# Queries in a stage of their own, scores in TensorE's row halves, five of eight units turned by DMA

### What does this kernel compute?

```python
Q = _conv(x, Wq, 1)
K = _conv(x, Wk, r)                      # r = 2
V = _conv(x, Wv, r)
...
attn = jnp.einsum('bhnd,bhmd->bhnm', Qh, Kh) * scale + bias
attn = jax.nn.softmax(attn, axis=-1)
out = jnp.einsum('bhnm,bhmd->bhnd', attn, Vh)
...
p = _conv(out, Wproj, 1)
mu = p.mean(axis=(0, 2, 3), keepdims=True)
var = p.var(axis=(0, 2, 3), keepdims=True)
p = (p - mu) * jax.lax.rsqrt(var + EPS)
p = p * bn_gamma[None, :, None, None] + bn_beta[None, :, None, None]
y = x + p
yt = y.transpose(0, 2, 3, 1)             # then normalized over channels
```

### What was edited?

The queries of all chunks are computed in a stage of their own between the first and the attention stage, and written to memory in two parts. The attention stage keeps the keys and values of one image for all four pairs and loads them once per image. A head's scores use three matmuls per 512 keys on its 64 rows (the product of the two low parts is no longer computed); the second half of one unit's keys alternates with the first half of the next unit's, which is the other head's, in the other row half. Three double banks of PSUM hold scores instead of two. Units 0, 1, 3, 4 and 6 of a pair are turned by DMA, units 2, 5 and 7 by TensorE, through the banks that also hold the product with the values and the projection. GpSimd splits units 0, 3 and 6 and the attention output; ScalarE and VectorE split units 1 and 4.

```diff
-    k_scr = nc.dram_tensor("k_scr", (B, NH, 2, DK, NR), F32, kind="Internal").ap()
+    k_scr = nc.dram_tensor("k_scr", (B, CT, P, 2, NR), F32, kind="Internal").ap()
+    q_scr = nc.dram_tensor("q_scr", (B * NCH, CT, P, 2, CH), F32, kind="Internal").ap()
...
+        queries(nc, x_chunks, wq, q_scr, B, C, CT, CH, NCH, DK)
+        attention(nc, wp, ident, stats, k_scr, v_scr, f_scr, q_scr, p_scr,
                   B, C, CT, NR, MT, CH, NCH, DK)
...
-        k_dst = k_scr.rearrange("b (ct hh) s d (t m) -> b s hh t d ct m", hh=2, m=P)
+        k_dst = k_scr.rearrange("b ct p s (t m) -> b s t p ct m", m=P)
...
-                                for hh in range(2):
-                                    act.dma_start(k_dst[b, part, hh, u * 2 + j],
-                                                  src[hh * DK:(hh + 1) * DK, :, :].bitcast(F32)
-                                                  ).then_inc(k_stored, 16)
+                                act.dma_start(k_dst[b, part, u * 2 + j], src[:, :, :].bitcast(F32)
+                                              ).then_inc(k_stored, 16)
...
+def queries(nc, x_chunks, wq, q_scr, B, C, CT, CH, NCH, DK):
...
+                    if there(t + 2, CHUNKS):
+                        sp.wait_ge(x_lo_done, CT * t + CT)
+                        sp.dma_start(x_in[:, j], x_chunks[(t + 2) // NCH, (t + 2) % NCH]).then_inc(x_landed[j], 16)
+                    for p in range(CT):
+                        sp.wait_ge(q_lo_done, CT * t + p + 1)
+                        sp.dma_start(q_scr[t, p], q_sb[:, p].bitcast(F32)).then_inc(q_stored[p], 16)
...
+            @block.tensor
+            def _(pe):
+                def step(t, j, u):
+                    for p in range(CT):
+                        wait(pe, q_lo_done, CT * (t - 1) + p + 1)
+                        for ct in range(CT):
+                            if p == 0:
+                                pe.wait_ge(x_lo_done, CT * t + ct + 1)
+                                if isinstance(t, int) and t == 0:
+                                    pe.wait_ge(w_lo_done, ct + 1)
+                            for n, (w, a) in enumerate(((wq_hi, x_hi), (wq_lo, x_hi), (wq_hi, x_lo))):
+                                mm = nc.tensor.matmul(q_ps[p][:, :], w[:, ct, p * P:(p + 1) * P], a[:, j, ct, :],
+                                                      start=(ct == 0 and n == 0), stop=(ct == CT - 1 and n == 2))
+                        mm.then_inc(q_sum, 1)
+                run(pe, step)
...
+                def q_high(t):
+                    for p in range(CT):
+                        act.wait_ge(q_sum, CT * t + p + 1)
+                        wait(act, q_stored[p], 16 * t)
+                        nc.scalar.mul(q_sb[:, p, 0, :], q_ps[p][:, :], SCALE).then_inc(q_hi_done, 1)
...
+    SLOTS, GROUP = 3, 3
+    HM = MT // 2
+    MOVED = {0: 0, 1: 1, 3: 2, 4: 3, 6: 4}
+    NM = len(MOVED)
+    POOLED = {0: 0, 3: 1, 6: 2}
+    TURNED = {2: 0, 7: 0, 5: 1}
+    assert PU == 2 * NT and CT == 4 and (CHUNKS - 2) % GROUP == 0 and GROUP == SLOTS
...
+        k_sb = sb("k_sb", [P, CP, 2, NR], F32R)
+        v_sb = sb("v_sb", [P, CP, MT, 2, P], F16)
...
+        def place(p, k, half=None):
+
+            mt = slice(None) if half is None else slice(half * HM, (half + 1) * HM)
+            return slice(None), p % 2, k % 2, mt, slice(k // 2 * P, (k // 2 + 1) * P)
+
+        def probs_at(p, k):
+            return t_probs[:, TURNED[k]] if k in TURNED else probs[:, (NM * p + MOVED[k]) % 2]
...
+        def slot(phase, p, k):
+            return s_ps[(PU * (CP * phase + p) + k) % SLOTS]
...
+                def q_load(c, p):
+                    sp.dma_start(q_in[:, p % 2].bitcast(F32), q_scr[c, p]).then_inc(q_landed[p % 2], 16)
+
+                def k_load(b, p):
+                    sp.dma_start(k_sb[:, p].bitcast(F32), k_scr[b, p]).then_inc(k_landed[p], 16)
+
+                def v_load(b, p):
+                    sp.dma_start(v_sb[:, p], v_scr[b, p]).then_inc(v_landed[p], 16)
+                    sp.dma_start(f_sb[:, p, :], f_scr[b]).then_inc(v_landed[p], 16)
...
+                        if there(pair - 1, PAIRS) and there(pair + 3, PAIRS):
+                            kc, kp = (c, CP - 1) if p == 0 else (c + 1, p - 1)
+                            if (first if p == 0 else last):
+                                k_load(kc // NCH, kp)
+                            else:
+                                sp.sem_inc(k_landed[kp], 16)
...
+                def half_scores(c, p, k, phase, m, n):
+                    hh, nt = k % 2, k // 2
+                    own = slice(hh * DK, (hh + 1) * DK)
+                    q_part, k_part = ((0, 0), (0, 1), (1, 0))[n]
+                    return nc.tensor.matmul(slot(phase, p, k)[:, m * CH:(m + 1) * CH],
+                                            q_in[own, p % 2, q_part, nt * P:(nt + 1) * P],
+                                            k_sb[own, p, k_part, m * CH:(m + 1) * CH],
+                                            start=(n == 0), stop=(n == 2))
+
+                def scores(c, p, k, phase):
+                    unit = PU * (CP * c + p) + k
+                    begins, ends = there(unit, UNITS), there(unit - 1, UNITS)
+                    if begins and k == 0:
+                        pe.wait_ge(k_landed[p], 16 * c + 16)
+                        pe.wait_ge(q_landed[p % 2], 16 * (CP // 2 * c + p // 2) + 16)
+                    if begins:
+                        wait(pe, exp_done, unit - SLOTS + 1)
+                    for n in range(3):
+                        if ends:
+                            if k:
+                                mm = half_scores(c, p, k - 1, phase, 1, n)
+                            else:
+                                mm = half_scores(*pair_at(c, p, 1), PU - 1, phase if p else phase - 1, 1, n)
+                        if begins:
+                            half_scores(c, p, k, phase, 0, n)
+                        if ends and n == 2:
+                            mm.then_inc(scores_ready, 1)
...
-                def q_half(c, p, half):
-                    for ct in (2 * half, 2 * half + 1):
-                        pe.wait_ge(x_lo_done, CT * c + ct + 1)
-                        for n, (w, a) in enumerate(TERMS):
-                            mm = nc.tensor.matmul(g_ps[:, :], w[:, ct, p * P:(p + 1) * P], a[:, ct, :],
-                                                  start=(ct == 0 and n == 0), stop=(ct == CT - 1 and n == 2))
-                    if half:
-                        mm.then_inc(q_sum, 1)
...
-                    ps = s_ps[k % 2]
-                    for n, q in enumerate((q_x, q_y)):
-                        for m in range(NR // CH):
-                            mm = nc.tensor.matmul(ps[:, m * CH:(m + 1) * CH],
-                                                  q[:, p % 2, hh, nt * P:(nt + 1) * P],
-                                                  k_sb[:, p % 2, hh, m * CH:(m + 1) * CH],
-                                                  start=(n == 0), stop=(n == 1))
...
+                def turned_v(pair, p, n):
+                    act.wait_ge(v_turned, 3 * pair + n + 1)
+                    nc.scalar.mul(pt_hi[place(p, (5, 7, 7)[n], (0, 0, 1)[n])],
+                                  v_ps.rearrange("p (t n) -> p t n", n=P), P_SCALE).then_inc(vt_hi_done, 1)
+
+                def turned_g(pair, p, n):
+                    act.wait_ge(g_turned, 3 * pair + n + 1)
+                    nc.scalar.mul(pt_hi[place(p, (2, 2, 5)[n], (0, 1, 1)[n])],
+                                  g_ps.rearrange("p (t n) -> p t n", n=P), P_SCALE).then_inc(gt_hi_done, 1)
+
+                def split(c, p, k):
+                    buf, before = moved_at(c, p, k)
+                    act.wait_ge(exp_done, PU * (CP * c + p) + k + 1)
+                    wait(act, half_lo_done[buf], before)
+                    wait(act, hi_moved[buf], 16 * before)
+                    nc.scalar.mul(half_hi[:, buf, :], probs_at(p, k), P_SCALE).then_inc(half_hi_done[buf], 1)
...
+                    bias = neg_max[:, k % 4:k % 4 + 1]
+                    if k in POOLED:
+                        i = POOLED[k]
+                        bias = shift[:, i:i + 1]
+                        nc.scalar.activation(bias, neg_max[:, k % 4:k % 4 + 1], ACT.Identity,
+                                             bias=log_scale[:, :]).then_inc(shift_done, 1)
+                        act.wait_ge(shift_done, len(POOLED) * pair + i + 1)
...
+                            if k < 3 and there(pair - 1, PAIRS):
+                                turned_v(pair - 1, p1, k)
+                            if k in (4, 5) and there(pair, PAIRS):
+                                turned_g(pair, p, k - 4)
...
+                            if k in (2, 5) and there(pair, PAIRS):
+                                split(c, p, k - 1)
...
+                def split(c, p, k):
+                    buf, before = moved_at(c, p, k)
```

(188 more changed lines are left out.)

524 lines of the change are left out of this document (253 added, 271 removed).

### What does the profiler show before the change?

How to read it: one execution, slowest core, us unless ns; L and a number is a source line. 1 busy time by engine, 2 the same in 40 slices (tenths; PEclk the granted TensorE clock), 3 DMA queues, 4 the chain that set the end, 5 groups by cost and what they waited for, 6 DMA issues and landing times. The chain is left out here.

```text
span 4489.5 us, 74384 instructions
## 1 busy us (share of the span) xinstructions
PE 4108.5 (92%) x21656; PEld 2800.9 (62%) x21656; DVE 3270.9 (73%) x3618; ACT 2943.7 (66%) x4724; POOL 1266.2 (28%) x1442
## 2 busy tenths in 40 slices
PE   7999999589999999999999999999999999999787
PEld 6787878356666666666666666666666666665332
DVE  2112020678888888888888888888888888887699
ACT  2011010577777777777777777777777777776687
POOL 5544543022222222222222222222222222221443
PEclk9999999799999999999999999999999999999899
DMA  4222221678777777777777777777777778776897
GB/s 136 70 84 79 71 83 51 166 163 185 177 187 181 179 187 179 184 187 179 183 185 183 188 183 175 192 182 181 189 179 186 185 180 191 182 181 143 304 348 256
DMA packets 1359295, 774.93 MB, mean 173 GB/s; under 512 B 1124752, under 2 KB 1173904, under 8 KB 1359248
## 3 DMA queue, kind: packets, MB, share of 16 engines
q1 hardware_dynamic: 1306960, 749.18, 67.2%
q10 hardware_dynamic: 52288, 25.18, 2.3%
HBM read 346.30 MB, written 92.28 MB: 98 GB/s over the span
## 5 line engine op out<-in xcount | busy, mean ns | idle before, releaser
L847 DVE TENSOR_REDUCE neg_max<-s_ps 128x1 f32<-128x1024 f32 x1024 | 1250.7, 1221 | 368.8 <-PE s_ps L624 365.9
L754 ACT ACTIVATE probs<-s_ps,neg_max 128x1024 f32<-128x1024 f32 x1024 | 1142.2, 1115 | 310.8 <-DVE neg_max L847 308.0
L915 POOL TENSOR_TENSOR inv_wide<-inv,ones 128x128 f32<-128x128 f32 x512 | 218.5, 448 | 1975.0 <-DVE inv L864 1002.4
L639 PE MATMUL t_ps<-ident,probs 128*128 128x128 f32 x4096 | 560.5, 281 | 189.0 <-ACT probs L754 187.7
L824 DVE SCALAR_TENSOR_TENSOR half_lo<-probs,half_hi 128x1024 f16<-128x1024 f32 x512 | 660.2, 1289 | 94.8 <-ACT half_hi L733 83.4
L624 PE MATMUL s_ps<-k_sb,q_x 128*128 128x512 f32 x2048 | 697.9, 422 | 5.7 <-DMA q_y<-q_x 4.5
L739 ACT ACTIVATE pt_hi<-t_ps 128x512 f16<-128x512 f32 x1024 | 557.1, 595 | 213.2 <-PE t_ps L639 197.8
L733 ACT ACTIVATE half_hi<-probs 128x1024 f16<-128x1024 f32 x512 | 544.6, 1064 | 209.7 <-DMA pt_hi<-half_hi 180.0
L639 PEld LDWEIGHTS t_ps<-ident,probs 128*128 128x128 f32 x4096 | 454.6, 142 | 363.6 <-ACT probs L754 347.7
L832 DVE SCALAR_TENSOR_TENSOR pt_lo<-t_ps,pt_hi 128x512 f16<-128x512 f32 x1024 | 651.3, 677 | 11.8 <-ACT pt_hi L739 6.6
L624 PE MATMUL s_ps<-k_sb,q_y 128*128 128x512 f32 x2048 | 646.4, 397 | 0.0
(11 more groups left out here) (97 smaller groups left out, 6349.6 us busy)
## 6 DMA issues: line engine op xcount, KB each, us to landing
k_sb<-k_scr SPq DMA_DIRECT2D x256, 512.0 KB, 4.4
v_sb<-v_scr SPq DMA_DIRECT2D x128, 512.0 KB, 6.1
x_in<-x SPq DMA_DIRECT2D x63, 1024.0 KB, 7.7
x_in<-x SPq DMA_DIRECT2D x128, 256.0 KB, 3.6
q_x<-q_y SPq DMA_DIRECT2D x256, 128.0 KB, 2.4
q_y<-q_x SPq DMA_DIRECT2D x256, 128.0 KB, 2.5
p_scr<-proj SPq DMA_DIRECT2D x128, 256.0 KB, 2.4
p_in<-p_scr SPq DMA_DIRECT2D x32, 1024.0 KB, 7.4
```

The costliest lines, as they stand in the source:

```text
L639: mm = nc.tensor.transpose(t_ps[half][:, i * P:(i + 1) * P], probs[:, k % 2, m * P:(m + 1) * P], ident[:, :])
L754: nc.scalar.activation(probs[:, k % 2, :], s_ps[k % 2][:, :], ACT.Exp, bias=neg_max[:, k % 2:k % 2 + 1], accum_out=sums[:, p % 2, k % NT, ...
L847: nc.vector.tensor_reduce(neg_max[:, b], s_ps[k % 2][:, :], AX.X, ALU.max, negate=True).then_inc(max_done, 1)
L915: last = nc.gpsimd.tensor_tensor(inv_wide[:, i], inv[:, 2 * half + i, :].unsqueeze(2).to_broadcast([P, 2, DK]), ones.rearrange("p (h d) -> ...
```

### How fast was the old version?

| quantity | value |
|---|---|
| median time of three runs | 4475.84 us |
| profiled execution, its time | 4491.34 us |
| its span | 4489.5 us |
| TensorE matmuls busy | 4108.5 us (92%) |
| VectorE busy | 3270.9 us (73%) |
| ScalarE busy | 2943.7 us (66%) |
| GpSimd busy | 1266.2 us (28%) |
| DMA moved | 774.93 MB, mean 173 GB/s |

### What was expected?

The prediction let TensorE set attention's pace, about 18.1 us in a 21.2 us period with no engine having slack. From 4476 us it took 563 saved and added 365 for the query stage: 4278 us, between 4110 and 4460.

### Did it help?

New time over old: 1.011, so slower.

The changed kernel took 4527.18 us (median of 4 runs, 4517.67 to 4536.41), the kernel before 4477.18 us beside it: a ratio of 1.011, with a 95% interval of 1.0083 to 1.0137. It is slower by about 50 us, where 4278 us was forecast.

A forecast was written before the change was run, and what follows sets the result against it.

The forecast's parts named there:

- allowance: Attention pair: 3.1 us added to TensorE's 18.1, because with four engines at 15 to 19 us none has slack; period 21.2.
- The new stage: Separate query stage: 32 chunks of 48 matmuls at 0.23 us, TensorE-bound, 353 us, plus perhaps 12 to fill and drain.
- TensorE's saving: Attention pair: TensorE falls from 24.2 to about 18.1 us through query matmuls (2.8), one turn fewer (1.1) and scores (2.2).
- the saving of 2.2 us that was forecast for the scores: Scores, per pair: 32 matmuls (7.4 us) become 48 in row halves, overlapping by two, 24 times 0.215, 5.2 us.
- The period: Attention, per pair of heads: falls from 25.6 to 21.2 us, 4.4 us each, 563 us saved over 128 pairs.
- The new load on GpSimd: Attention pair: GpSimd gets three splits of 1,024 elements, up to 2.6 us per half, and stands between 15 and 19 us.
- The named risk: Scores: row halves do not overlap, 48 times 0.23 us, period near 25.3, about 4800 us; chance of slower overall 0.18.

### Why was the prediction wrong?

**The main cause.** A stage for the queries alone costs 351 us, and attention without them is shorter by only 302 us: 23.4 instead of 25.8 us a pair of heads, where 23.1 would have been needed and 21.2 was forecast. The forecast took the pair as TensorE's work plus an allowance. It failed in two terms. TensorE's work and gaps are 20.0 us instead of 18.1, and two disturbances that were not in the sum cost 0.9 us a pair on average, one at each turn of a loop, one at each change of image. What held the pair at its length was the way in which TensorE, ScalarE and VectorE wait for each other, more than TensorE's work. With the changed kernel at 4527 us, cutting two splits on ScalarE and VectorE to an eighth brought it to 4322 us, although TensorE's work was the same; leaving out 1.85 us a pair of TensorE's work brought only 4490 us. Writing the loop out brought 4459 us, and keeping the first image's keys 4487 us. The splits alone, or the loop alone, are worth more than the 50 us that were lost, the loads of keys 40.

**The new stage was right.** Forecast were 365 us, 353 of matmuls and 12 for filling and draining; 351 were measured, with TensorE busy for 351.4 of 352 us.

**TensorE's saving was mis-sized.** The prediction took TensorE from 24.2 to 18.1 us a pair; it is 20.0, work and gaps together. The scores were the wrong term. Their matmuls use half of TensorE's rows, six of them to a step, and were taken to overlap by two. They do overlap, but a step of six takes 0.89 us until the next work starts, where 0.65 was taken (three times 0.215). This is 1.9 us a pair over eight steps. The four matmuls of full height that a step had before come to about 0.92 us (four times 0.23), so the saving of 2.2 us that was forecast for the scores all but vanished. The figure of 0.215 was the pace inside a run of matmuls on column halves, in the kernel before, and left out what stands at its ends. Replacing the six by three of full height gave 0.70 us for a step between other work of full height, so up to 0.2 us a step goes with the change of tile shape. The Trainium skill says on its page TensorEngine Tiling (Array Packing), under Key Properties, that a change of tiling mode drains TensorE. The trace agrees in kind: the weight load behind each step shows 0.36 us of idle time by issue, and none without the change of shape. But without the row halves the kernel took only 72 us less (4456 us).

**The period was taken from busy shares, and the order of work was missed.** The prediction counted VectorE at 18 us or less (17.2 measured) and GpSimd at 15 to 19 (13.3), concluded that no engine has slack, and added 3.1 us to TensorE. TensorE's waits in the undisturbed pair are 2.4 us. That they fit into the allowance is luck, as it was not made from them; as a sum, the 1.3 us by which that pair is over 21.2 stand in TensorE's term. But less work for TensorE does not bring them back, since the waits grow in its place (from 2.6 to 3.6 us a pair with 1.85 us less work, summed over each undisturbed pair, medians). The timeline puts these waits down to the order of the work, on engines that have idle time. ScalarE makes unit 1's high part (1.06 us) while the turned quarter lies ready in the bank that the product with the values needs; VectorE makes its low part (1.48 us in the pair shown, 1.79 in the median) while complete scores wait for their maximum. With both parts cut short the median pair fell from 22.59 to 21.41 us. With 1.85 us less TensorE work instead it fell by 0.3. No run changed the order alone, so the order is read from the timeline and the cost of the two parts is what was shown.

**The new load on GpSimd was priced for GpSimd alone.** VectorE's low part of unit 1 took 1.37 to 2.31 us in the 119 pairs in which it started while GpSimd made the low part of the attention output, and it always ended 1.08 us after that; unit 4's, with GpSimd idle, took 1.22 us. The prediction has VectorE at one price for all splits. How much of the pair this costs no run separates.

**Two disturbances were not in the sum at all.** Three double banks for eight units a pair make the loop body three chunks long, and at eight of its nine turns ScalarE stood still for 3.0 to 5.7 us, put down to issue. Without the loop the kernel took 69 us less, of which the nine slow pairs are 51; the kernel before, with one chunk in the body, had no such stop (none over 1.8 us). And keys kept per image are loaded by 1 MB at a time into a queue in which ten transposes a pair must pass: one took 4.4 us against a median of 1.27, and about four pairs at a change of image took 25 to 27.5 us. Without these loads the kernel took 40 us less.

**The sum.** Over 128 pairs, 1.3 us more in the undisturbed pair are 166 us; with 69 and 40 us this makes 275 of the 287 us by which attention (3001 us) exceeds 128 times 21.2. The sum is not exact, because its parts overlap: without the loop the median pair was also shorter (22.35 us), 10 instead of 22 pairs took 23 to 25 us, and the granted clock over attention was 0.99, as before the change, instead of 0.97. Why the scattered pairs of 23 to 24 us came with the loop stays open.

**The named risk did not come.** Had the row halves run one after the other, which was put at about 4800 us, a step of six would take 1.38 us (six times 0.23); it takes 0.89.

### What carries over to other kernels?

Work moved to a stage of its own costs its full time, and the stage that it left gives back only what was on its own path: put the break-even (here 23.1 us a pair) beside the next limit of that stage, and look for the waits that the order of each engine's work will make. Work given to an engine with room to spare can still hold up another engine. Price a group of small tiles from the start of the group to the start of what follows, not from the pitch inside it. A buffer count that multiplies a loop body and a rare large load in a queue of short transfers are costs that appear in no average share.

### What did the runs show of the hardware?

- With a loop over three chunks ScalarE stopped for 3.0 to 5.7 us at eight of nine turns, and the pair at each turn took 27 to 29 us (once 32.7). The same instructions in straight code did not stop, though they were fetched through the same queues in 147 and 116 packets (172 and 202 with the loop).
- Six half-height matmuls of 512 columns occupied TensorE for 0.89 us until the next shape, three of full height for 0.70. The overlap of row halves is real (0.89 is less than six times 0.23), but in groups of six it cost about as much as the four full-height matmuls of the kernel before, four times 0.23 us.
- GpSimd split 1,024 elements in 1.04 us (high part) and 2.14 us (low part).
- VectorE's low part of 1,024 elements, which reads two tiles in SBUF, took 1.22 us with GpSimd idle and 1.37 to 2.31 us when it started during GpSimd's subtraction of two tiles; it ended 1.08 us after that in all 119 cases. With 128 elements it took 0.28 us alone and up to 1.40. GpSimd's next operation in turn took 2.03 instead of 1.04 us. VectorE's maxima over PSUM kept their 1.2 us beside any work of GpSimd.
- The second DMA transpose queued behind a load of 1 MB took 4.38 us to issue, against a median of 1.27. Without these loads the kernel took 40 us less.
